# A two-layer graph attention block for 64 graphs: first product by banks for four graphs, W2's score columns by VectorE, another order of loads

### What does this kernel compute?

```python
def gat_layer(x, mask, W, a_src, a_dst, bias, concat):
    xl = (x @ W).reshape(B, N, H, F)
    asrc = jnp.einsum('bnhf,hf->bnh', xl, a_src)
    adst = jnp.einsum('bnhf,hf->bnh', xl, a_dst)
    e = jax.nn.leaky_relu(asrc[:, :, None, :] + adst[:, None, :, :], 0.2)
    e = jnp.where(mask[..., None], e, -1e9)
    attn = jax.nn.softmax(e, axis=1)
    out = jnp.einsum('bsdh,bshf->bdhf', attn, xl)
    ...
    return out + bias

mask = (adj > 0) | jnp.eye(N, dtype=bool)[None]
h = jax.nn.elu(gat_layer(x, mask, W1, att_src1, att_dst1, b1, concat=True))
h = gat_layer(h, mask, W2, att_src2, att_dst2, b2, concat=False)
return _layernorm(x + h)
```

### What was edited?

For graphs 0 to 3 product 1, the mask addition and the drain go bank by bank, with one count of the semaphores for each bank; from graph 4 on they stay whole. VectorE makes both the high and the low part of W2's score columns, straight from PSUM, where ScalarE and GpSimd made them before; their products on TensorE are split over steps 2 and 3. The column sums of W2 go from step 5 into step 4, behind `combine1`. The low part of W1's second half is made before the score columns. SyncE's loads stand in another order, with a wait for W1T among them and two loads that were ScalarE's; two filler matmuls in step 3 and two at the start are gone. The core of the diff:

```diff
-    WARM = 8
+    WARM = 6
...
+    SPLIT = 4
...
+        def by_bank(g, j=HG - 1):
+
+            return HG * g + j + 1 if g < SPLIT else g + 1 + SPLIT
+
+        def banks(g):
+            return [slice(j, j + 1) for j in range(HG)] if g < SPLIT else [slice(0, HG)]
...
             sp.dma_start(w1T[:, 0:HH].rearrange("p h c k -> p (h c k)"), W1T[:, 0:HH * D]).then_inc(w1T_in, 16)
+            sp.dma_start(w1[:, 0].rearrange("p j n -> p (j n)"), W1[0:P]).then_inc(w1_first_in, 16)
             load_xT(0)
-            sp.dma_start(w1[:, 0].rearrange("p j n -> p (j n)"), W1[0:P]).then_inc(w1_first_in, 16)
+
+            sp.wait_ge(w1T_in, 16 * 3)
             load_adj(0)
-            sp.dma_start(w2[:, :, 0:DO], W2.rearrange("(h p) n -> p h n", p=P)).then_inc(w2_in, 16)
+            sp.dma_start(b1_all[:].rearrange("p j n -> p (j n)"), b1.partition_broadcast(P)).then_inc(b1_in, 16)
             load_xT(1)
+            sp.dma_start(w2[:], W2.rearrange("(h p) n -> p h n", p=P)).then_inc(w2_in, 16)
             load_adj(1)
             load_xT(2)
             load_adj(2)
+            sp.dma_start(b2_all[:], att2_b2[2 * D:3 * D].partition_broadcast(P)).then_inc(b2_in, 16)
...
-            def low_w2(heads, columns):
-                nc.gpsimd.tensor_tensor(w2_lo[:, heads, columns], w2[:, heads, columns], w2_hi[:, heads, columns].bitcast(F32),
-                                        ALU.subtract).then_inc(w2_ready, 1)
+            def low_w2(h):
+                nc.gpsimd.tensor_tensor(w2_lo[:, h, 0:DO], w2[:, h], w2_hi[:, h, 0:DO].bitcast(F32), ALU.subtract).then_inc(w2_ready, 1)
...
                 if 1 <= t < 1 + H:
                     pool.wait_ge(w2_hi_ready, 1)
-                    low_w2(slice(t - 1, t), slice(0, DO))
-                if t == H:
-                    pool.wait_ge(w2_hi_ready, 2)
-                    low_w2(slice(0, H), slice(DO, W2C))
...
             def leaky1(g):
-                act.wait_ge(xl_done, g + 1)
+                act.wait_ge(xl_done, by_bank(g))
                 act.wait_ge(z1_made, g + 1)
...
-                if t == 4:
-                    act.wait_ge(w2_scores_ready, 1)
-                    nc.scalar.copy(w2_hi[:, :, DO:W2C], w2[:, :, DO:W2C]).then_inc(w2_hi_ready, 1)
...
-            act.dma_start(b1_all[:].rearrange("p j n -> p (j n)"), b1.partition_broadcast(P)).then_inc(b1_in, 16)
             act.dma_start(att2_rows[:], att2_b2[0:2 * D].rearrange("(k p) -> k p", p=P)).then_inc(att2_in, 16)
-            act.dma_start(b2_all[:], att2_b2[2 * D:3 * D].partition_broadcast(P)).then_inc(b2_in, 16)
...
             def layer2_scores():
-                dve.wait_ge(w2_scores_made, 1)
-                nc.vector.tensor_copy(w2[:, :, DO:W2C], ps_xl2[:, 0:2 * H].rearrange("p (h s) -> p h s", h=H)).then_inc(w2_scores_ready, 1)
+                dve.wait_ge(w2_scores_made, HG)
+                scores = ps_xl2[:, 0:2 * H].rearrange("p (h s) -> p h s", h=H)
+                nc.vector.tensor_copy(w2_hi[:, :, DO:W2C], scores).then_inc(w2_scores_ready, 1)
+                dve.wait_ge(w2_scores_ready, 1)
+                nc.vector.tensor_tensor(w2_lo[:, :, DO:W2C], scores, w2_hi[:, :, DO:W2C].bitcast(F32), ALU.subtract).then_inc(w2_scores_ready, 1)
...
             def xl_out(g):
                 if g == 0:
                     dve.wait_ge(bias1_ready, 1)
-                nc.vector.tensor_tensor(xl[:, g % LR], ps_xl[:, :, 0:GW], bias1[:], ALU.add).then_inc(xl_done, 1)
+                for j in banks(g):
+                    nc.vector.tensor_tensor(xl[:, g % LR, j], ps_xl[:, j, 0:GW], bias1[:, j], ALU.add).then_inc(xl_done, 1)
...
             def mask_scores1(g):
-                source = ps_xl[:, :, HH * F:GW:2].unsqueeze(3).broadcast_to([P, HG, HH, P])
-                every_head = mask[:, g % MR].unsqueeze(1).unsqueeze(1).broadcast_to([P, HG, HH, P])
                 dve.wait_ge(mask_done, g + 1)
-                dve.wait_ge(xl_made, g + 1)
-                nc.vector.tensor_tensor(masked1[:, g % 2].rearrange("p (j h) n -> p j h n", j=HG), source, every_head,
-                                        ALU.add).then_inc(masked1_done, 1)
+                for j in banks(g):
+                    count = j.stop - j.start
+                    source = ps_xl[:, j, HH * F:GW:2].unsqueeze(3).broadcast_to([P, count, HH, P])
+                    every_head = mask[:, g % MR].unsqueeze(1).unsqueeze(1).broadcast_to([P, count, HH, P])
+                    dve.wait_ge(xl_made, HG * g + j.stop)
+                    nc.vector.tensor_tensor(masked1[:, g % 2].rearrange("p (j h) n -> p j h n", j=HG)[:, j], source, every_head,
+                                            ALU.add).then_inc(masked1_done, 1)
 
...
-                if t == 3:
+                if t == 4:
                     layer2_scores()
...
             dve.wait_ge(w1_in, 16)
             nc.vector.tensor_copy(w1_hi[:, KC - 1, :, 0:HH * F], w1[:, KC - 1]).then_inc(w1_hi_ready, 1)
+            dve.wait_ge(w1_hi_ready, 1)
+            low_w1(KC - 1).then_inc(w1_ready, 1)
             dve.wait_ge(w1_scores_made, 1)
             nc.vector.tensor_copy(w1_score_columns(w1_hi), ps_w1_scores).then_inc(w1_hi_ready, 1)
             dve.wait_ge(w1_hi_ready, 2)
...
                                     ALU.subtract).then_inc(w1_ready, 1)
             dve.wait_ge(w1_hi_first_ready, 1)
             low_w1(0).then_inc(w1_ready, 1)
-            low_w1(KC - 1).then_inc(w1_ready, 1)
...
             def layer2_column_sums():
-                pe.wait_ge(w2_ready, H + 1)
+                pe.wait_ge(w2_scores_ready, 2)
+                pe.wait_ge(w2_ready, H)
...
-            def layer2_scores():
+            def layer2_scores(heads):
                 pe.wait_ge(att2_done, 1)
                 pe.wait_ge(w2T_done, KC)
-                for h in range(H):
+                for h in heads:
...
-            def product1(x_part, w_part, first=False, final=False):
-                for j in range(HG):
-                    for c in range(KC):
-                        last = nc.tensor.matmul(ps_xl[:, j, 0:GW], x_part[:, c, :], w_part[:, c, j, :],
-                                                start=(first and c == 0), stop=(final and c == KC - 1))
-                return last
-
-            def product1_first(g):
+            def product1(g):
                 if g == 0:
                     pe.wait_ge(w1_hi_first_ready, 1)
                     pe.wait_ge(w1_hi_ready, 2)
-                after(pe, xl_done, g)
                 pe.wait_ge(x_hi_done, g + 1)
-                product1(xT_hi[:, g % RING], w1_hi, first=True)
-
-            def product1_rest(g):
-                pe.wait_ge(x_lo_done, g + 1)
-                product1(xT_lo[:, g % RING], w1_hi)
-                if g == 0:
-                    pe.wait_ge(w1_ready, KC + 1)
-                product1(xT_hi[:, g % RING], w1_lo, final=True).then_inc(xl_made, 1)
+                for j in banks(g):
+                    if g > 0:
+                        pe.wait_ge(xl_done, by_bank(g - 1, j.stop - 1))
+                    for x_part, w_part in ((xT_hi, w1_hi), (xT_lo, w1_hi), (xT_hi, w1_lo)):
+                        if x_part is xT_lo:
+                            pe.wait_ge(x_lo_done, g + 1)
+                        if w_part is w1_lo and g == 0:
+                            pe.wait_ge(w1_ready, KC + 1)
+                        for jj in range(j.start, j.stop):
+                            for c in range(KC):
+                                last = nc.tensor.matmul(ps_xl[:, jj, 0:GW], x_part[:, g % RING, c, :], w_part[:, c, jj, :],
+                                                        start=(x_part is xT_hi and w_part is w1_hi and c == 0), stop=(w_part is w1_lo and c == KC - 1))
+                            if w_part is w1_lo:
+                                last.then_inc(xl_made, 1)
...
             def product2_first(g):
                 if g == 0:
-                    pe.wait_ge(w2_hi_ready, 2)
+                    pe.wait_ge(w2_hi_ready, 1)
+                    pe.wait_ge(w2_scores_ready, 2)
+                    pe.wait_ge(w2_ready, H)
                 after(pe, xl2_done, g)
                 pe.wait_ge(h_hi_done, g + 1)
                 product2(hT_hi[:, g % 2], w2_hi, first=True)
 
             def product2_rest(g):
-                if g == 0:
-                    pe.wait_ge(w2_ready, H + 1)
                 product2(hT_hi[:, g % 2], w2_lo)
...
             def logits1(g):
                 after(pe, lrelu1_done, g)
-                pe.wait_ge(masked1_done, g + 1)
                 for h in range(H):
+                    if h % HH == 0:
+                        pe.wait_ge(masked1_done, by_bank(g, h // HH))
                     last = nc.tensor.transpose(ps_z1[:, h, :], masked1[:, g % 2, h], ident[:])
                 last.then_inc(z1_made, 1)
...
                     product2_first(t - 6)
                 if live(t):
-                    product1_first(t)
-                    product1_rest(t)
+                    product1(t)
```

(17 more changed lines are left out.)

### What did one profiled run look like?

The page is one execution under the profiler, slowest core; times in us unless marked ns, Lnnn a source line. Parts: engine busy times, 40 slices in busy tenths (PEclk is TensorE's granted clock), DMA queues, the critical chain, the costliest instruction groups (busy, mean ns, idle before and its releaser), DMA issues.

```text
span 368.1 us, 9310 instructions
## 1 busy us (share of the span) xinstructions
PE 356.0 (97%) x2893; PEld 347.6 (94%) x2893; DVE 316.3 (86%) x874; ACT 330.7 (90%) x1225; POOL 305.6 (83%) x623
## 2 busy tenths in 40 slices
PE   8989999999999999999999999999999999999982
PEld 8879999999999999999999999999999999999870
DVE  2666788999889998998999999889889988999895
ACT  2679999999999999999999999999999999999951
POOL 2769888998988999889888988989899898876961
PEclk9999999999999999999999999999999999999996
DMA  7722212333322233332122333322233211111012
GB/s 231 267 75 74 74 35 67 100 102 102 102 70 66 69 102 102 100 102 96 50 70 90 102 102 101 102 72 69 65 100 102 74 58 59 32 57 53 36 59 85
DMA packets 20024, 31.93 MB, mean 87 GB/s; under 512 B 2308, under 2 KB 7048, under 8 KB 19976
## 3 DMA queue, kind: packets, MB, share of 16 engines
q1 hardware_dynamic: 19248, 30.42, 25.4%
q10 hardware_dynamic: 728, 0.92, 0.9%
HBM read 22.94 MB, written 8.39 MB: 85 GB/s over the span
## 4 chain that ended last, share of the span: by engine, by line
PE 88%; ACT 4%; DVE 3%; issue 2%; DMA 1%; POOL 1%; POOLq 0%; DVEq 0%; ACTq 0%
PE ps_xl L645 23%; PE ps_xl L620 23%; PE ps_u L670 14%; PE ps_zp L683 7%; PE ps_l L641 7%; PE ps_zp L614 7%; PE ps_l L677 2%; PE ps_z L691 2%; ACT prob L358 1%; ACT lrelu L352 1%; DMA w1T<-in_W1T_dram 1%; PE ps_zp L732 1%; DVE resid L526 1%; DVE hT L498 0%; PE ps_xl L607 0%
## 5 line engine op out<-in xcount | busy, mean ns | idle before, releaser
L293 POOL TENSOR_TENSOR hT_lo<-hT,hT_hi 128x256 fp32r<-128x256 f32 x128 | 94.0, 754 | 28.9 <-ACT hT_hi L363 27.7
L358 ACT ACTIVATE prob<-lrelu,negmax 128x128 f32<-128x128 f32 x256 | 102.8, 418 | 0.0
L279 POOL TENSOR_SCALAR attn<-prob,rden 128x128 f32<-128x128 f32 x256 | 90.4, 372 | 5.3 <-DVE rden L519 3.3
L352 ACT ACTIVATE lrelu<-ps_zp,xl 128x128 f32<-128x128 f32 x256 | 73.4, 378 | 1.1 <-PE ps_zp L683 1.0
L670 PE MATMUL ps_u<-attn1T,xl 128*128 128x128 f32 x512 | 67.7, 275 | 0.1
L670 PEld LDWEIGHTS ps_u<-attn1T,xl 128*128 128x128 f32 x512 | 62.2, 192 | 0.4 <-DVE hT L498 0.4
L526 DVE SCALAR_TENSOR_TENSOR resid<-ps_l,rden,x_sb 128x256 f32<-128x256 f32 x64 | 31.0, 484 | 29.2 <-PE ps_l L641 29.0
L358 ACT ACTIVATION_READ_ACCUMULATOR prob<-lrelu,negmax 128x1 f32 x256 | 54.5, 213 | 0.0
L645 PE MATMUL ps_xl<-w_hi,hT_hi 128*128 128x258 f32 x256 | 53.1, 329 | 0.0
L267 POOL TENSOR_TENSOR xT_lo<-xT_sb,xT_hi 128x256 fp32r<-128x256 f32 x64 | 46.7, 729 | 3.4 <-DVE w_lo L452 3.2
L487 DVE TENSOR_TENSOR masked<-ps_xl,mask 128x512 f32<-128x512 f32 x64 | 42.4, 662 | 7.8 <-PE ps_xl L620 7.8
(11 more groups left out here) (77 smaller groups left out, 828.8 us busy)
## 6 DMA issues: line engine op xcount, KB each, us to landing
xT_sb<-in_xT_dram SPq DMA_DIRECT2D x32, 256.0 KB, 2.8
x_sb<-in_x_dram SPq DMA_DIRECT2D x32, 256.0 KB, 2.7
out_dram<-y_sb SPq DMA_DIRECT2D x32, 256.0 KB, 2.0
adj_sb<-in_adj_dram SPq DMA_DIRECT2D x32, 128.0 KB, 2.1
w<-in_W_dram SPq DMA_DIRECT2D x1, 512.0 KB, 8.2
w1T<-in_W1T_dram SPq DMA_DIRECT2D x1, 256.0 KB, 2.9
w1T<-in_W1T_dram ACTq DMA_DIRECT2D x1, 256.0 KB, 3.9
w<-in_W_dram SPq DMA_DIRECT2D x1, 256.0 KB, 5.4
```

The lines of the kernel that those rows point to most:

```text
L279: last = nc.gpsimd.tensor_scalar(attn1[:, g % 3, h], prob1[:, g % 2, h], rden1[:, g % 3, h:h + 1], 1.0, ALU.mult, ALU.mult)
L293: nc.gpsimd.tensor_tensor(hT_lo[:, g % 2, heads], hT[:, g % 2, heads], hT_hi[:, g % 2, heads].bitcast(F32), ALU.subtract).then_inc(h_lo_do ...
L352: last = nc.scalar.activation(lrelu1[:, g % 3, h], ps_z1[:, h, :], ACT.Prelu, bias=xl[:, g % LR, h // HH, target:target + 1], alpha=NEG_SLOPE)
L358: return nc.scalar.activation(prob1[:, b, h], lrelu1[:, g % 3, h], ACT.Exp, bias=negmax1[:, b, h:h + 1], accum_out=den1[:, b, h:h + 1])
```

### What were the times without the change?

| | before |
|---|---|
| median of 3 runs | 369.3 us |
| profiled execution: own time, span | 369.91 us, 368.1 us |
| granted TensorE clock, mean | 0.991 |
| TensorE matmuls busy | 356.0 us (97%) |
| ScalarE busy | 330.7 us (90%) |
| VectorE busy | 316.3 us (86%) |
| GpSimd busy | 305.6 us (83%) |
| chain of waits that ended last: TensorE, ScalarE, VectorE, DMA | 88%, 4%, 3%, 1% |
| HBM traffic | 31 MB, 85 GB/s over the span |

### What happened to the run time?

Run time went down by 0.68%.

The changed kernel takes 367.62 us (median of 6 runs, 366.72 to 368.59) against 369.68 us before (6 runs): the ratio is 0.9932, with a 95% interval of 0.991 to 0.9953. That is 2.5 us faster by the ratio (1.7 to 3.3 us) and 2.06 us by the medians.

What follows compares the result with a forecast made beforehand. TensorE, with no gap through the middle, was taken as the bound, so only time before about 31 us could be won. Terms 0.7, 0.7 and 1.6 sum to 3.0 us, less 0.2: 369.3 - 2.8 = 366.5 us, 8 in 10 between 365.2 and 368.2.

Steps and rivals of the forecast that it cites:

- GpSimd's wait costs TensorE 1.6 us: Graph 1's attention: GpSimd stood 2.74 us for ScalarE's cast, TensorE waited 1.34 and 0.26 us; VectorE making both parts wins 1.6 us.
- Splitting W2's score products and dropping the filler gives 0.7 us together with the half-bank mask: Steps of graphs 2 and 3: second half replaces 0.61 us filler matmuls, half-bank mask shortens the logits' wait; 0.7 us.
- Graph 0 gains 0.7 us from a low part of W1 made early and from product 1, mask and drain going bank by bank: Graph 0: one subtraction ahead of the score columns, about 0.6 us off the chain; with banks releasing TensorE sooner, 0.7 us.
- The loads' new order could give all back: Early loads: if W2 or the second adjacency pair lands over 4 us later, time is about 371 us; slower: 0.06.
- the 0.2 us that the forecast took off for ScalarE following late: Deduction of 0.2 us from the 3.0 us sum, since ScalarE, nearly full, may not follow at once.

### Why was the prediction right, and where it was not?

The forecast was 366.5 us, 2.8 us faster, within 365.2 to 368.2; measured were 367.62 us. The main cause of the gain is the one that was named as the largest: GpSimd no longer waits for ScalarE's cast of W2's score columns, and so TensorE no longer waits for GpSimd. A step here begins on TensorE with product 1 of its graph; the wait fell into steps 4 and 5. They took 9.45 us before and 7.38 after. With only that part done to the old kernel they took 7.40 us, and the kernel 368.41 us, 1.7 us less by the ratio and 1.3 by the medians; with only that part undone in the new kernel (with the column sums back in their step) they took 9.55 us, and the kernel 370.2 us, as much as the old one.

Step by step, on TensorE's timelines of before and after:

- *GpSimd's wait costs TensorE 1.6 us.* Right, but sized too small: 9.45 us (21.81 to 31.26) against 7.38 (21.07 to 28.45) is 2.07 us. The rows of idle time, 1.34 and 0.26 us, count from the end of a pipelined matmul. By the starts it is more: eight products that start at 29.58 let the next transposes start at 30.47, 0.89 us on; the eight that started at 23.36 could have done so at 24.25, and the transposes came at 25.76; then the second pair, due 0.22 us after the first, came 0.69 us after it. That is 1.51 + 0.47 = 1.98 us.
- *Splitting W2's score products and dropping the filler gives 0.7 us together with the half-bank mask.* Right: steps 2 and 3 took 6.78 us before (15.03 to 21.81) and 5.87 us after (15.20 to 21.07), 0.91 us. The two need each other: with the products put back in one piece the steps took 6.59 us, with the banks taken out 6.47 us, so that either alone is worth 0.2 or 0.3 us of the 0.91. The medians (367.66 and 367.65 us) cannot show it.
- *Graph 0 gains 0.7 us from a low part of W1 made early and from product 1, mask and drain going bank by bank.* This step failed in the profiled pair: product 1 of graph 1 began at 11.85 us before and at 11.90 after. The forecast counted the subtraction as taken off the chain, which it is only where VectorE waits for W1's score columns. In the changed kernel's execution their products on TensorE were done at 7.47 us, before VectorE came to them, and VectorE's queue was the chain, from the cast of W1's second half to the drain: moving one subtraction in it only put the score columns behind the subtraction, so TensorE stood 0.99 us before product 1 of graph 0, whose program waits for them (their high part was done at 8.80 us, the product began at 8.90). With its place alone put back the kernel took 367.09 us, no worse than with it moved.
- In other executions the same step held. Where the score products took 3.6 to 3.8 us and VectorE did wait for them, the old kernel's program came to graph 1 3.89 us after their end (9.35 to 13.24 us, in the old kernel with only W2's score columns moved; 3.89 also in the old kernel itself, 7.96 to 11.85). The new program took 3.24 us (9.03 to 12.27 us with W2's products in one piece, 8.90 to 12.14 with W2's score columns as before): 0.65 us less, or 0.45 with the loads in the old order (8.96 to 12.40 us). How often an execution is of the one kind or the other is not known, so neither is what the step is worth in the median.
- In the profiled execution the subtraction also grew to 1.10 us, since the new order brings x after W1, so that GpSimd's work on x falls on the same time. It took 1.09 or 1.10 us in three other forms of the kernel with the new order, and 0.69 us with the loads put back in the old one. On this a page of the Trainium skill bears, "SBUF — State Buffer", section "Who interferes with whom": a VectorE instruction with two SBUF inputs contends with a GpSimd instruction that reads SBUF. The trace agrees: 1.10 against 0.69 us for the subtraction, and 0.86 against 0.40 us for GpSimd's cast that overlaps it.
- *The loads' new order could give all back.* The direction was right, the size was not. W2's cast began at 12.64 us, not 10.89, and graph 0's leaky-relu at 13.60, not 11.99; but this cost only the wait of graph 1's transposes, 0.25 us of their weight load, and nothing where graph 1 began after 12 us. With the old order of loads the time was 367.33 us, the same within the interval.

The sum, then: 2.07 + 0.91 from steps 2 to 5, less 0.05 in the head and 0.12 in step 1 (11.85 to 15.03 before, 11.90 to 15.20 after), is 2.81 us, which is the shift of layer 2's start (31.26 to 28.45 us). That it meets the forecast's 2.8 us is luck: 0.75 us were missing in graph 0, and the other two terms gave 0.47 and 0.21 us more than they were counted at. The middle carries the shift on: the last high product of layer 2 starts at 355.6 us before and 352.7 after. Nothing of it is lost behind layer 2's start, so the 0.2 us that the forecast took off for ScalarE following late were not needed there. The medians of all runs differ by less, 2.06 us, and the interval of the ratio holds 2.81; what the typical execution gains or loses in the head is not settled.

### What carries over to other kernels?

When a saturated engine waits early on, follow its releaser back through the other engines' programs: here a cast of eight columns, placed last in ScalarE's step, held GpSimd, GpSimd held the next graph's attention, and that held TensorE. Two tiny operations on an engine that has the data at hand removed 2 us. Count what such a wait costs by the starts of the instructions around it, not by the idle time alone, and before an operation is moved ahead within a queue, see whether the queue itself is the chain: then the order changes who waits, not the end, and it pays only where the queue waits for something that comes later. Compare two traces step by step, too: a total over several steps hid 0.25 us of the 0.72 that the split gave, since another step had moved the other way.

### What was not expected of the hardware?

The same sixteen products for W1's score columns took 273 ns each in some executions and 421 ns in others, with one program or another. The rows of these instructions (minimum, median and maximum ns, first and last start), and under each the window from 6 to 7 us; first the changed kernel:

```profile
L741 PE MATMUL ps_zp<-att,w1T x16: 273/273/377, 5.4 to 7.2; 128*128 128x128 f32 x16
```

```profile
6.00:7.00 1.00, 1.00 (x12) 1.00 (x11) 0.00 (x0) 0.00 (x0) 0.09 (x1) 1.00 0.57 159
```

and then the changed kernel with the loads as before:

```profile
L739 PE MATMUL ps_zp<-att,w1T x16: 421/421/582, 5.2 to 8.5; 128*128 128x128 f32 x16
```

```profile
6.00:7.00 1.00, 1.00 (x6) 1.00 (x6) 0.20 (x1) 0.62 (x1) 0.48 (x2) 1.00 1.03 277
```

The granted clock reads 1.00 in both windows, full speed (2.4 GHz), and in both TensorE had run filler matmuls and then stood for W1T, 1.31 and 1.06 us. The DMA share, 0.57 and 1.03 in these rows, does not decide it: with W2's score columns as before the products took 422 ns at a share of 0.56 in the same microsecond, and without banks 274 ns at 0.70. Of the six profiled variants of the changed kernel, itself among them, three show 273 ns and three around 421. It moves the changed kernel's head (the time up to graph 1) by about half a microsecond (graph 1 begins at 11.65 to 11.90 us with 273 ns, at 12.14 to 12.40 with 421) and the old head by more: graph 1 began at 11.85 us in the kernel before, where the 16 took 2.79 us, and at 13.24 with only W2's score columns moved, where they took 3.78. So it is part of the spread between runs, and of any difference read from the heads of two single executions; what sets it was not tried.
